# A decoder layer with window attention and routed experts: VectorE's order of maxima, gates, picks and copies

## What was changed

The operations stay as they are and change places within their engines' orders. On VectorE the seventh maximum of a round (`soft_max(b, 6)`) goes ahead of the gates, the cross maximum ahead of the picks of experts, and the copies go behind the next item's first maximum; in round 7, which has no next item, they go behind the last gather of the round. In round 8 the gather of the attention's last two groups goes ahead of the cross residual. On TensorE and ScalarE the turning of the cross probabilities and its eviction move up by a place.

```diff
--- before.py
+++ after.py
@@ -867,12 +867,12 @@
                     attend(b, 5)
                 if front:
                     score(b + 1, 0)
+                if tail:
+                    tail_p2t(t1)
                 if late:
                     late_rk(t2)
                 if second:
                     make_context(SETUP + 3)
-                if tail:
-                    tail_p2t(t1)
 
                 if front:
                     if first:
@@ -1061,10 +1061,10 @@
                     ins.then_inc(freed["cs"], 1)
                 if att:
                     probs_copy(b, 6)
+                if tail:
+                    evict("p2t", t1, p2t[:].rearrange("k t p -> k (t p)"), job_bank["p2t"][0:LK, 0:TB * P])
                 if front:
                     exps(b + 1, 0)
-                if tail:
-                    evict("p2t", t1, p2t[:].rearrange("k t p -> k (t p)"), job_bank["p2t"][0:LK, 0:TB * P])
 
                 if att:
                     probs_copy(b, 7)
@@ -1362,12 +1362,14 @@
 
                 if att:
                     invert(b, 1)
+                if tail and not att:
+                    gather(t1, 3)
                 if late:
                     cross_residual(t2)
                 if att:
                     soft_max(b, 2)
 
-                if tail:
+                if tail and att:
                     gather(t1, 3)
                 if att:
                     keep_v(b)
@@ -1400,10 +1402,9 @@
 
                 if att:
                     invert(b, 5)
+                    soft_max(b, 6)
                 if late:
                     best_gates(t2)
-                if att:
-                    soft_max(b, 6)
                 if first:
                     for i in range(5, 7):
                         add_bias(i)
@@ -1422,17 +1423,17 @@
                     bias_scores()
                 if second:
                     add_bias(SETUP + 2)
-                if late:
-                    best_experts(t2)
-
-                if att:
-                    invert(b, 7)
                 if tail:
                     cross_max(t1)
                 if late:
-                    copies(t2)
+                    best_experts(t2)
+
+                if att:
+                    invert(b, 7)
                 if front:
                     soft_max(b + 1, 0)
+                if late and not (att and not front):
+                    copies(t2)
                 if second:
                     add_bias(SETUP + 3)
 
@@ -1441,6 +1442,8 @@
                 if front:
                     soft_max(b + 1, 1)
                     invert(b + 1, 0)
+                if late and att and not front:
+                    copies(t2)
                 if late:
                     rows(t2)
```

More of the change, by code:

```diff
@@ L1424, in round_ @@
                     add_bias(SETUP + 2)
+                if tail:
+                    cross_max(t1)
                 if late:
@@ L1429, in round_ @@
                     invert(b, 7)
-                if tail:
-                    cross_max(t1)
-                if late:
-                    copies(t2)
                 if front:
                     soft_max(b + 1, 0)
+                if late and not (att and not front):
+                    copies(t2)
                 if second:
```

## What the kernel has to compute

```python
# 16 heads of 16 columns; position i sees i-63 to i
scores = einsum('bhsd,bhtd->bhst', q, k) * SCALE + window_mask
x = layernorm(x + (softmax(scores) @ v) @ W_out)
...
# one head over the context
x = layernorm(x + softmax((x @ Wq + bq) @ (ctx @ Wk + bk).T / 16) @ (ctx @ Wv + bv))
...
# 32 experts, the best 4 of each row
gates = sigmoid(x @ expert_sel.T);  sel_val, sel_idx = top_k(gates, 4)
x = layernorm(x + sum over the 4 of sel_val * (relu(x @ keys[e]) @ values[e]))
```

## Baseline

| | |
|---|---|
| time, median of 3 runs | 467.59 us (466.57 to 468.37) |
| profiled execution | 466.88 us, span 465.1 us |
| busy, share of the span | PE 75%, DVE 63%, ACT 51%, POOL 49% |
| chain that ended last, by engine | PE 30%, DVE 25%, issue 13%, DMA 11%, ACT 11%, POOL 7% |
| one round of the loop | 28.03 us, from the gates' reciprocal at 182.21 us to the next at 210.24 us |
| first fetch of the expert stage lands | 298.8 us |

### Its profile

One profiled execution on the slowest core, in us unless ns is written; L12 is line 12 of the kernel. 1 busy time (PEld: TensorE's weight loads), 2 busy tenths in 40 slices (PEclk: granted clock), 3 DMA queues, 4 the chain that ended last, 5 costly groups with the idle time before them and its releaser, 6 DMA issues.

```text
span 465.1 us, 11246 instructions
## 1 busy us (share of the span) xinstructions
PE 348.7 (75%) x3297; PEld 279.8 (60%) x3297; DVE 295.3 (63%) x842; ACT 235.5 (51%) x908; POOL 227.4 (49%) x256
## 2 busy tenths in 40 slices
PE   5799999998989889898777630399898889890000
PEld 3657866786867767677555520398777778680000
DVE  2334453578777776877776745187777777770496
ACT  2264655676767768586771212065555455530036
POOL 7121221223736537374575265157777777776000
PEclk9999999999999999999996555599999999995555
DMA  6411615126362543536271121446655666630994
GB/s 176 112 47 37 170 36 149 47 49 176 107 174 91 153 141 97 153 102 175 76 217 57 36 92 63 146 130 202 186 180 180 191 176 192 175 91 0 349 405 147
DMA packets 60840, 63.71 MB, mean 137 GB/s; under 512 B 16425, under 2 KB 53638, under 8 KB 60811
## 3 DMA queue, kind: packets, MB, share of 16 engines
q1 hardware_dynamic: 53131, 46.48, 35.3%
q0 software_dynamic: 7680, 16.87, 10.1%
HBM read 35.94 MB, written 27.36 MB: 136 GB/s over the span
## 4 chain that ended last, share of the span: by engine, by line
PE 30%; DVE 25%; issue 13%; DMA 11%; ACT 11%; POOL 7%; SPq 1%; POOLq 1%; DVEq 1%; ACTq 0%
ACT pb L976 9%; POOL parts L571 4%; PE bank_m L647 4%; DVE mx L1181 3%; PE bank_m L656 3%; PE bank_m L951 3%; PE bank_t L690 2%; PE bank_s L931 2%; PE bank_s L680 2%; DMA parts<-qx,xs 2%; PE bank_m L942 2%; DVE st L1205 2%; POOL rows L533 2%; PE bank_o L707 2%; DMA parts<-qx,wqkv_sb 1%
## 5 line engine op out<-in xcount | busy, mean ns | idle before, releaser
L523 POOL TENSOR_TENSOR pb<-pb,rs 128x512 f32<-128x512 f32 (+1 forms) x64 | 59.7, 933 | 122.0 <-DVE rs L1188 121.8
L976 ACT ACTIVATE pb<-bank_s,mx 128x128 f32<-128x128 f32 (+1 forms) x256 | 87.1, 355 | 34.0 <-DVE mx L1181 33.0
L533 POOL DMA_INDIRECT rows<-xs,slot x56 | 55.5, 992 | 26.6 <-issue 13.9
L985 ACT ACTIVATE pt<-bank_t 128x512 f32<-128x512 f32 (+1 forms) x64 | 38.4, 599 | 32.8 <-PE bank_t L690 32.6
L571 POOL DMA_INDIRECT parts<-qx,xs x48 | 47.3, 985 | 14.6 <-issue 12.8
L976 ACT ACTIVATION_READ_ACCUMULATOR pb<-bank_s,mx 128x1 f32 x256 | 52.8, 206 | 0.0
L690 PE MATMUL bank_t<-ident,pb 128*128 128x128 f32 (+1 forms) x256 | 40.8, 283 | 6.2 <-POOL pb L523 4.6
L1096 ACT ACTIVATE xt<-keys_sb 128x256 f32 x48 | 19.6, 408 | 44.0 <-PE bank_t L942 30.5
L1181 DVE TENSOR_REDUCE mx<-bank_s 128x4 f32<-128x512 f32 (+1 forms) x64 | 38.7, 606 | 2.9 <-PE bank_s L680 2.4
L690 PEld LDWEIGHTS bank_t<-ident,pb 128*128 128x128 f32 (+1 forms) x256 | 27.5, 135 | 14.3 <-issue 6.7
L1188 DVE RECIPROCAL rs<-rsum 128x4 f32<-128x4 f32 x64 | 11.2, 175 | 39.1 <-ACT pb L976 36.9
(11 more groups left out here) (205 smaller groups left out, 792.2 us busy)
## 6 DMA issues: line engine op xcount, KB each, us to landing
xs<-rows SPq DMA_DIRECT2D x48, 129.0 KB, 2.3
rows<-pad_rows SPq DMA_DIRECT2D x8, 516.0 KB, 7.3
keys_sb<-in_L_ffn_keys SPq DMA_DIRECT2D x16, 256.0 KB, 3.2
values_sb<-in_L_ffn_values SPq DMA_DIRECT2D x8, 512.0 KB, 6.3
keys_sb<-parts SPq DMA_DIRECT2D x8, 512.0 KB, 6.6
values_sb<-parts SPq DMA_DIRECT2D x8, 512.0 KB, 12.6
xg<-rows SPq DMA_DIRECT2D x24, 129.0 KB, 2.2
wqkv_sb<-rows SPq DMA_DIRECT2D x24, 129.0 KB
```

Of the source, the lines that this page charges most:

```text
L523: pool.tensor_tensor(out=p3, in0=p3, in1=rs[u][:].unsqueeze(2).broadcast_to([P, GP, kw]), op=ALU.mult)\
L533: pool.indirect_dma_start(rows_dram, bass.IndirectOffsetOnAxis(ap=slot_of(b)[:, n:n + 1], axis=0), xs_of(b)[:, t, k, :], None).then_inc(sc ...
L976: ins = act.activation(pb[u][:, f], bank_s[u][:, f], ACT.Exp, bias=mx[u][:, a:a + 1], accum_out=rsum[u][:, a:a + 1])
L985: act.activation(pt[g % 2][0:kw, :], bank_t[0:kw, :], ACT.Copy).then_inc(pt_done, 1)
```

## Timing with the edit

New time over old: 0.9867, so faster.

The kernel takes 461.54 us after the change (median of 4 runs, 461.27 to 462.57), against 467.98 us before (466.57 to 469.21) in the same comparison. The ratio is 0.9867 with a 95% interval of 0.9835 to 0.9900: 6.4 us faster. The profiled executions are single ones: 466.88 us before and 462.57 us after, so the two traces differ by only 4.3 us. They are compared stretch by stretch for that reason.

What follows compares the result with a forecast made beforehand. The prediction took VectorE's maxima and ScalarE's exponentials, releasing each other in turn, to bound the loop, with no engine full. It summed 467.6 - 7 (five rounds) - 1.6 (behind the loop) = 459.0 us, between 455.0 and 464.0.

Steps and rivals of the forecast that it cites:

- No engine is full: In the loop, VectorE's maxima and ScalarE's exponentials release each other in turn; a round lasts about 28.0 us.
- The seventh maximum ahead of the gates: In each loop round, taking this maximum before the gates ends ScalarE's idle 1.11 us; counted as 1.0 us a round.
- The passage to the next item: At the wrap, ScalarE's 1.70 us wait behind the copies shrinks; 0.4 us counted, as copies delay second maximum and last gather.
- The five full rounds: Rounds 2 to 6, which have all parts, gain 1.4 us each: 7 us.
- Behind the loop: TensorE's waits of 1.20 and 1.77 us for two gathers shrink as both move up; 1.6 of 2.97 us counted.
- The expert stage: After the loop and its last rounds, this stage only starts sooner; no gain of its own was counted.

## Looking back

### Why the prediction was right in its direction and wrong in its parts

The forecast was 459.0 us, between 455.0 and 464.0; 461.54 us was measured. The direction and the range held; of the 8.6 us that the sum took off, 6.4 came.

The main cause of the measured gain is that VectorE's copies no longer stand ahead of the next item's first maximum. With that move alone the loop round fell from 28.03 to 26.62 us, where the whole change has 26.72, and the kernel ran at 0.9900 of the time before (0.9868 to 0.9933), the whole change at 0.9867 (0.9835 to 0.9900). What it removed was above all a wait of TensorE: 1.0 of these 1.41 us a round, spent waiting for the turned cross probabilities, whose eviction ScalarE did behind the exponentials that waited for that maximum. The move suffices for the loop's gain; that it is needed isn't shown, as the whole change also puts that eviction ahead of the exponentials, and no run does this alone. The other single move, the seventh maximum ahead of the gates, is a second cause: alone it took the round to 27.13 us and the kernel to 0.9881 (0.9841 to 0.9921), so the times of the whole kernel don't rank the two. In the single traces the expert stage began 6.68 us earlier with the copies' move alone, 5.68 with the seventh maximum alone and 4.95 with everything, so what else was moved shows no gain there.

- "No engine is full." This step left out the engine that comes nearest to full. TensorE was busy 25.06 of 28.03 us in it. Over the kernel before, the whole change and six partial versions, its busy time in a round stayed between 24.8 and 25.1 us while the round went from 28.03 down to 26.51. Only 2.97 us of its idle time were there to be won, and the forecast priced the waits of ScalarE and VectorE without asking what TensorE would wait for instead. The Trainium skill (Perfetto Trace Analysis, Identifying the Most-Contended Engine) warns that matmul busy time is a poor measure of how near a kernel is to its limit, and names the floating-point work done and the weight loads' share in its place; the weight loads were busy 20.27 of 26.72 us here, so by that share more room would be left than the rounds gave. That TensorE sets the floor is argued from its constant busy time; no run made its work shorter.
- The seventh maximum ahead of the gates was given 1.0 us a round. Alone it measured 0.90 (27.13 us): TensorE's waits of 0.7 us for the scaled and 0.5 us for the cross probabilities went, and one of 0.4 us for the gather that still stands behind the gates came. With the rest in place it adds 0.14 (26.86 to 26.72 us): the rest had already removed the 0.5 us, and for the 0.7 us that it still removes, TensorE's waits for gathers rise from 0.3 to 1.1 us.
- The passage to the next item, where its first maximum is now taken ahead of the copies, was given 0.4 us, because the copies were to delay the last gather as much as they freed. The term was mis-sized: the copies' move alone measured 1.41 us. The delay is real but small: with the whole change TensorE waits 0.37 us for that gather, and with the copies moved behind it too the round fell by 0.21 us.
- The five full rounds were to give 7 us and gave 6.12. That the sum came so near is luck: the passage was counted too low, and that the two parts overlap was not counted at all. The cross maximum ahead of the picks, with the earlier turning of the cross probabilities, earned nothing that the rounds show: the copies' move alone has a round of 26.62 us, and with these added to it 26.86.
- Behind the loop 1.6 us were forecast for two gathers moved up at the end of round 7 and in round 8, and the traces show a loss of 0.84 us from the cross residual of round 7 to the last copies. The forecast read one releaser of each wait. The wait of 1.20 us ahead of the attention's product went, but the output projection's wait of 1.77 us only fell to 1.56, as it also needs a PSUM bank that the cross residual frees. From the output residual of round 7 to that of round 8 it took 21.27 us, and 21.53 with both moves undone, a difference that these single traces don't resolve: another order with both moves took 21.58 us. Two costs were not foreseen. In round 7 TensorE's granted clock fell from 1.00 to 0.50 for about 3 us, and from its cross residual to its output residual it took 10.24 us instead of 9.23. And where no attention fills the time, the picks had been done while VectorE waited for the cross scores; put behind the cross maximum they cost 0.65 us up to the next cross residual, which came back when they were put first again in those rounds (4.62 against 5.27 us).
- The expert stage was to start sooner and nothing more. Its first tile came 4.95 us earlier. From there to the end the trace took 168.1 us instead of 167.5, within the 167.5 to 169.0 us that the eight traces took.

Of the 6.4 us between the medians the traces show these 4.95 up to the expert stage and 0.65 us lost behind it. The traced execution after the change was the slowest of its four (462.57 us) and the traced one before was below its median (466.88 against 467.98 us); the rest is not traced. With everything but the seventh maximum moved, executions took 458.56 us at a mean granted clock of 0.895 and 463.30 us at 0.885, so part of such scatter goes with TensorE's clock.

### What to carry to other kernels

When engines release each other in turn, count first the idle time of the engine with the most work in the round, here 2.97 of 28.03 us: a new order that leaves its work as long can win no more. Moves that remove the same wait count once, and each can bring a new wait with it: 0.90 and 1.17 us gave 1.31 together. Before a wait is written off as won, look for its second condition (a bank, a buffer) and for what will now stand behind the operation that was put there. A place that costs nothing visible in the full rounds can be bad in the last ones, where the picks no longer fell into a wait and cost 0.65 us.

### What the runs showed of the hardware

The same first operation of the copies, on 128x8 elements, took 1.03 us in the loop before the change, 0.76 to 0.87 us after it, 0.37 us or less with the copies' move alone and 0.16 us in rounds without attention. In the loop it ends each time within 0.04 us of GpSimd's multiplication of the probabilities: after the change at 186.80 us, where that one, begun at 185.74, ends at 186.78 us. Where it began after that multiplication had ended, in round 2 after the change (at 106.39 us, the multiplication ending at 106.35), it took 0.17 us. So VectorE is held, not slowed. The Trainium skill (SBUF — State Buffer, Who interferes with whom) says that the two engines share a port pair which one instruction holds to its end, and that VectorE's copies and `tensor_scalar` operations can need it; these traces agree.

Between the cross residual and the output residual of round 7, TensorE's granted clock fell from 1.00 to 0.50 after the change, and stayed at 1.00 before it. Early in that stretch TensorE waits for VectorE's copy of the values (`vw`, L1356). This wait took 1.38, 1.38, 1.38, 1.39 and 1.61 us in the five traces with the fall, and 1.16, 1.28 and 1.29 us in the three without. Whether this wait or something else in the new order tips the clock is not settled: all five have the cross maximum ahead of the picks and the three others don't, and there is one trace of each order.
